# Index cast dropped, one max transpose moved to another PSUM bank and behind head 0, and the copy of v moved between engines

## What was changed

Three things change. The indices of the top 2 experts are no longer copied from unsigned integers to floats by a cast of their own: the comparison that makes the one-hot marks reads the integers directly. Beside it, the scaling of the second layer's gate scores is one `scalar_tensor_tensor` with a broadcast operand where it was a `tensor_scalar` with two column scalars. The second half of the maxima is transposed into the numerator bank `pv[0]` instead of `stage[1]`, and on TensorE it stands behind the scores of head 0 instead of ahead of the projection of k; ACT's copy of it stands behind the exponentials of head 1 instead of ahead of head 0, and the waits that kept `stage[1]` in order move to the stages that follow. In the second layer the copy of v from PSUM to its tile moves from VectorE to ACT, where the first layer has it already. The deleted declarations of the float index tile and of its semaphore are left out below.

```diff
--- before
+++ after
...
@@ -440,6 +439,7 @@
...
         pv = [ctx.enter_context(nc.psum_tensor(f"a{layer}_pv{n}", [P, 512], F32)) for n in range(2)]
+        max_bank = (stage[0], pv[0])
 
@@ -908,13 +907,6 @@
...
 
-            def evac_v(i):
-                b, p = i.at(1), i.par(1)
-                dve.wait_ge(v_done, b + 1)
-                need(dve, pv_done, (b - 1) * GROUPS)
-                nc.vector.tensor_copy(v_ones[p][:].rearrange("p (n w) -> p n w", w=VW)[:, :, 0:HD],
-                                      stage[1][:].rearrange("p (n w) -> p n w", w=HD)).then_inc(v_ready, 1)
-
             def turned_lo(i, out, bank, hi_done, ready):
@@ -974,7 +966,8 @@
...
                 for c in range(TC):
-                    last = nc.vector.tensor_scalar(gate_scores[:, c, :], raw_scores[:, c, :], proj_rnorm[:, c:c + 1], temp_recip[:, 0:1], ALU.mult, ALU.mult)
+                    last = nc.vector.scalar_tensor_tensor(out=gate_scores[:, c, :], in0=raw_scores[:, c, :], scalar=proj_rnorm[:, c:c + 1],
+                                                          in1=temp_recip[:, 0:1].to_broadcast((P, E)), op0=ALU.mult, op1=ALU.mult)
                 last.then_inc(scores_ready, 1)
@@ -991,16 +984,12 @@
...
 
-            def index_to_float(i):
-                dve.wait_ge(index_done, i.at(-2) + 1)
-                nc.vector.tensor_copy(top_index_f[:].rearrange("p k c -> p c k"), top_index[:, :, 0:2]).then_inc(index_f_done, 1)
-
             def mark_chosen(i):
                 b = i.at(-2)
-                dve.wait_ge(index_f_done, b + 1)
-                nc.vector.tensor_tensor(one_hot[:].rearrange("p k c e -> p (k c) e"),
-                                        expert_iota[:].unsqueeze(1).to_broadcast((P, 2 * TC, E)),
-                                        top_index_f[:].rearrange("p k c -> p (k c)").unsqueeze(2).to_broadcast((P, 2 * TC, E)),
+                dve.wait_ge(index_done, b + 1)
+                nc.vector.tensor_tensor(one_hot[:],
+                                        expert_iota[:].unsqueeze(1).unsqueeze(1).to_broadcast((P, 2, TC, E)),
+                                        top_index[:, :, 0:2].rearrange("p c k -> p k c").unsqueeze(3).to_broadcast((P, 2, TC, E)),
                                         ALU.is_equal).then_inc(one_hot_done, 1)
@@ -1087,16 +1076,12 @@
...
                         pick_index(i)
-                    if h == GATE_AT + 4 and i.has(-2):
-                        index_to_float(i)
                     if h == O_AT + 1 and i.has(-1):
...
                         route_stats(i)
-                    if not causal and h == V_AT + 1 and i.has(1):
-                        evac_v(i)
                     if h == O_AT + 3 and i.has(-1):
@@ -1240,7 +1225,7 @@
...
                 turned = max_t[half][p]
-                nc.scalar.activation(turned[:], stage[half][0:MP * HH, 0:S // 2].bitcast(BF16), ACT.Copy).then_inc(max_t_ready, 1)
+                nc.scalar.activation(turned[:], max_bank[half][0:MP * HH, 0:S // 2].bitcast(BF16), ACT.Copy).then_inc(max_t_ready, 1)
                 act.wait_ge(max_t_ready, 2 * b + half + 1)
@@ -1309,15 +1294,15 @@
...
                     evac_q(i)
-                if i.has(0):
-                    stack_max(i, 0, 1)
                 if causal and i.has(2):
...
                         exponentials(i, h)
-                    if causal and h == V_AT + 1 and i.has(1):
+                    if h == V_AT + 1 and i.has(1):
                         evac_v(i)
+                    if h == 1 and i.has(0):
+                        stack_max(i, 0, 1)
                     if h == 1 and i.has(2):
@@ -1434,7 +1419,7 @@
...
                 wait_apart(pe, max_ready, 2 * i.at(d) + half + 1, consts_ready, N_READY)
-                turned = stage[half][0:MP * HH, 0:S // 2].bitcast(BF16)
+                turned = max_bank[half][0:MP * HH, 0:S // 2].bitcast(BF16)
                 for c in range(TC):
@@ -1448,13 +1433,7 @@
...
             def turn_max_late(i):
-                need(pe, ctx_t_ready, i.upto(2))
-                if soft:
-                    need(pe, sh_added, i.upto(-3))
-                else:
-                    need(pe, counted, i.upto(-3))
-                need(pe, v_ready, i.upto(0))
-                need(pe, x_updated, i.at(-1))
+                need(pe, heads_turned, 2 * i.at(0) - 1)
                 turn_max(i, 0, 1)
@@ -1466,7 +1445,8 @@
...
                 need(pe, r_xn_t_ready, b + 1)
-                need(pe, max_t_ready, 2 * i.upto(0))
+                need(pe, ctx_t_ready, i.upto(2))
+                need(pe, v_ready, i.upto(0))
                 if soft:
@@ -1594,6 +1575,7 @@
...
                     pe.wait_ge(v_ready, b + 1)
+                    pe.wait_ge(max_t_ready, 2 * b + 2)
                 if g % 2 == 0:
@@ -1613,8 +1595,6 @@
...
                     mix_group(i, -1, GROUPS - 1)
-                if i.has(0):
-                    turn_max_late(i)
                 if i.has(2):
@@ -1622,6 +1602,8 @@
...
                         score_head_t(i, h)
+                        if h == 0:
+                            turn_max_late(i)
                         if h % GH == 1 and h > GH:
```

More of the change, by code:

```diff
@@ L374, in layer_phase @@
         top_index = rsb("top_index", [P, TC, E], U32)
-        top_index_f = rsb("top_index_f", [P, 2, TC])
         below_top = rsb("below_top", [P, TC, E])
@@ L529, in layer_phase @@
         exps_done = rsem("exps_done")
-        index_f_done = rsem("index_f_done")
         one_hot_done = rsem("one_hot_done")
```

## The program it belongs to

```python
x = x + tanh(g_xattn[0]) * L0_xattn(_layernorm(x), ctx, ctx, ...)     # masked towards the future
x = x + tanh(g_ffn[0])   * L0_ffn(_layernorm(x), ...)                 # softmax gate, top 2, shared expert
x = x + tanh(g_xattn[1]) * L1_xattn(_layernorm(x), ctx, ctx, lens, ...)  # keys masked by length
x = x + tanh(g_ffn[1])   * L1_ffn(_layernorm(x), ...)                 # cosine gate, top 2

scores = jnp.einsum('bhsd,bhtd->bhst', qh, kh) * scale
probs = jax.nn.softmax(jnp.where(mask, -jnp.inf, scores), axis=-1)
out = jnp.einsum('bhst,bhtd->bhsd', probs, vh)

topk_v, topk_i = jax.lax.top_k(scores, 2)
comb = (jax.nn.one_hot(topk_i, NUM_EXPERTS) * topk_w[..., None]).sum(axis=1)
```

## Baseline

| | |
|---|---|
| time before, median of 3 runs | 1762.03 us (1760.3 to 1765.21) |
| the profiled execution: its own time, its span | 1762.03 us, 1760.3 us |
| busy: PE, PEld | 81%, 67% |
| busy: DVE, ACT, POOL | 62%, 41%, 43% |
| 100 to 500 us (attention, first layer): PE / DVE busy per 100 us | 85 to 89 us / 72 to 79 us |
| 900 to 1200 us (attention, second layer): PE / DVE busy per 100 us | 81 to 84 us / 85 to 87 us |
| 1400 to 1700 us (experts, second layer): PE / DVE busy per 100 us | 100 us / 55 to 56 us |

### Its profile

The page is one execution under the profiler, slowest core; times in us unless marked ns, Lnnn a source line. Parts: engine busy times, 40 slices in busy tenths (PEclk is TensorE's granted clock), DMA queues, the critical chain, the costliest instruction groups (busy, mean ns, idle before and its releaser), DMA issues. The chain is left out here.

```text
span 1760.3 us, 38352 instructions
## 1 busy us (share of the span) xinstructions
PE 1418.2 (81%) x11681; PEld 1170.6 (67%) x11682; DVE 1094.9 (62%) x3633; ACT 713.2 (41%) x1549; POOL 758.9 (43%) x662
## 2 busy tenths in 40 slices
PE   3798888888873677854888888878746999999997
PEld 3576767677652566634565555655425999999997
DVE  4587786867762343322788988887655455556543
ACT  2354545454431111102365555555422445444543
POOL 4334444444233555543234444444237245445422
PEclk9999999999986999985899999999877999999998
DMA  2433333333215566652334333332234424344322
GB/s 87 103 96 104 96 101 98 101 94 94 72 45 173 105 121 112 120 80 71 99 100 116 93 109 98 104 105 72 70 121 140 97 47 95 84 95 96 90 41 42
DMA packets 209178, 166.64 MB, mean 95 GB/s; under 512 B 21622, under 2 KB 201624, under 8 KB 208792
## 3 DMA queue, kind: packets, MB, share of 16 engines
q1 hardware_dynamic: 179480, 124.46, 25.4%
q0 software_dynamic: 28416, 40.03, 12.2%
q10 hardware_dynamic: 1152, 0.52, 0.1%
HBM read 63.27 MB, written 50.51 MB: 65 GB/s over the span
## 5 line engine op out<-in xcount | busy, mean ns | idle before, releaser
L1808 POOL DMA_INDIRECT out_rows<-e_y,e_token x68 | 110.6, 1626 | 227.5 <-DVE e_y L1864 207.7
L933 DVE TENSOR_REDUCE a_row_max<-a_scores 128x2 f32<-128x512 f32 x256 | 171.1, 681 | 41.8 <-PE a_scores L1570 40.5
L1890 ACT ACTIVATE e_h<-e_h,t_up_bias 128x256 f32<-128x256 f32 x272 | 110.3, 444 | 211.8 <-PE e_h L1926 211.0
L1265 ACT ACTIVATE s_w_rows<-a_scores_t 128x384 f32<-128x384 f32 (+1 forms) x256 | 137.6, 547 | 110.0 <-PE a_scores_t L1588 59.0
L1265 ACT ACTIVATE a_probs<-a_scores_t 128x384 f32<-128x384 f32 (+1 forms) x256 | 135.9, 546 | 112.5 <-PE a_scores_t L1588 62.6
L766 POOL DMA_INDIRECT routed_rows_dram<-r_rows,r_slot x128 | 128.0, 1000 | 94.5 <-issue 60.6
L1941 PE MATMUL e_y_bank<-e_down_hi,e_hidden_hi 128*128 128x256 f32 x544 | 158.3, 291 | 5.3 <-DVE e_hidden_lo L1837 5.3
L1808 POOL DMA_INDIRECT x_mid_dram<-e_y,e_token x76 | 118.7, 1562 | 90.1 <-DVE e_y L1864 51.9
L1926 PE MATMUL e_h<-e_xs_hi,e_up_hi 128*128 128x256 f32 x544 | 154.3, 284 | 2.2 <-DVE e_xs_lo L1829 1.9
L1941 PE MATMUL e_y_bank<-s_k_stack,e_hidden_hi 128*128 128x256 f32 x544 | 154.0, 283 | 0.0
L1926 PE MATMUL e_h<-e_xs_lo,e_up_hi 128*128 128x256 f32 x544 | 153.5, 282 | 0.0
(11 more groups left out here) (267 smaller groups left out, 4228.2 us busy)
## 6 DMA issues: line engine op xcount, KB each, us to landing
s_q_stack<-a_parts SPq DMA_DIRECT2D x384, 64.0 KB
s_k_stack<-a_parts SPq DMA_DIRECT2D x384, 64.0 KB
e_xs_rows<-routed_rows_dram SPq DMA_DIRECT2D x76, 258.0 KB
a_ctx_rows<-in_ctx SPq DMA_DIRECT2D x32, 256.0 KB, 3.5
t_up<-in_L_ffn_W SPq DMA_DIRECT2D x8, 1024.0 KB
t_down<-in_L_ffn_W SPq DMA_DIRECT2D x8, 1024.0 KB
x_rows<-in_x SPq DMA_DIRECT2D x16, 256.0 KB, 3.4
x_mid_dram<-x_rows SPq DMA_DIRECT2D x16, 256.0 KB
```

The costliest lines, as they stand in the source:

```text
L933: nc.vector.reduce_max(row_max[:, :, h], bank[:].rearrange("p (c t) -> p c t", c=TC), AX_X).then_inc(maxed, 1)
L1265: nc.scalar.activation(probs[h % NP][:, 0:width], scores_t[h % 2][:, 0:width], ACT.Exp).then_inc(probs_ready, 1)
L1808: pool.indirect_dma_start(out=x_acc, out_offset=bass.IndirectOffsetOnAxis(ap=token[p][:, c:c + 1], axis=0), in_=y[p][:, c, :], in_offset=N ...
L1890: nc.scalar.activation(out, h_bank[g][:, at:at + TS], act_func, bias=routed.up_bias[:, bass.ds(e * FC + fc, 1)]).then_inc(hidden_ready, 1)
```

## A guess before measuring

VectorE was taken as the fuller engine in the second layer, TensorE in the first. Gains of 42 us (14 steps of 3) and 10 us (15 of 0.7) sum to 52: 1762 - 52 = 1710 us, range 1688 to 1737.

## Timing with the edit

Change in run time: +0.64%.

The changed kernel takes 1771.71 us (median of 11 runs, 1765.82 to 1778.42) beside 1761.26 us for the kernel before on the same chips: the ratio is 1.0064, with a 95% interval of 1.0045 to 1.0082. By the medians it is slower by 10.45 us, where 52 us less were forecast.

A forecast was written before the change was run, and what follows sets the result against it.

The forecast's parts named there:

- TensorE no longer sits 1.72 us (second layer) or 1.37 us (first layer) ahead of the transpose: At a step's start: TensorE's wait goes; the first layer counts 0.7 us in 15 steps, 10 us.
- 3 us of 3.9 in a step: Second layer: VectorE's four pieces give 3.9 us; 3 us counted as TensorE's waits come sooner, 42 us over 14 full steps.
- VectorE's 1.16 us ahead of k: Second layer's step: VectorE's waiting for k goes because TensorE projects k sooner, counted as 1.2 us.
- The cast's 1.7 us: Second layer's step: the cast, held until POOL's subtraction ends, goes; mean 1.68 us over 13 steps, counted as 1.7.
- The copy of v, moved to ACT, gives 0.6 us: Second layer's step: VectorE's 0.68 us copy goes to half-idle ACT, about 0.6 us net of overlap.
- the scaling of the gate scores 0.4: Second layer's step: two scalings of tiny rows, 0.85 us beside a POOL operation, shrink to about 0.4; 0.4 us counted.
- the sum: Both attention phases: 42 us from the second layer and 10 us from the first, 52 us; expert phases unchanged.
- The other side: Both layers: the outcome if ACT's later copy holds TensorE and POOL's hold only moves, about 1775 us; slower had chance 0.03.
- ACT's later copy of the maxima: Ahead of the first mixing and second eight heads, it might hold TensorE some 2 us in each step of both layers.
- POOL's hold: On VectorE: the wait for POOL might only move to the next VectorE operation; part of the 1775 us case.

## Looking back

### Why the prediction was wrong

The prediction was 1710 us, 52 us less than before; the kernel became 10 us slower. **The main cause is the move of the maxima's transpose behind head 0: alone it took 1791.1 us beside 1768.06 (ratio 1.0143), because it joins two short waits of TensorE at each step's start into one of 2.5 to 3.1 us, behind which the granted clock falls to 1.2 GHz.** The rest of the change alone gained 11 us (1756.66 us, ratio 0.9941).

- *TensorE no longer sits 1.72 us (second layer) or 1.37 us (first layer) ahead of the transpose, so its work comes sooner.* This is the step that failed. The wait went, but nothing behind it came sooner: VectorE was still turning and scaling the heads of the batch before, and took no row maximum in that time. TensorE ran two heads ahead and then waited for head 0's row maxima. With the move alone, a step of the second layer at full clock took 28.57 us, as before (28.47). The prediction took such waits for a discount on the gain (3 us of 3.9 in a step); with the slower clock they were more than the whole of it.
- *VectorE's 1.16 us ahead of k are a wait for the projection of k.* So the profile's row names it, but before the change the projection ended at 1102.15 us, 0.1 us after VectorE had become free, and VectorE began only at 1103.19. What was late was the signal of its end: TensorE's completions reach the other engines late while POOL issues its indirect stores at the end of a step. Made about 2 us earlier against these stores, the projection was seen 2.77 us after its end where it had been 0.88, and VectorE idled 0.93 us in the step after the change. With the stores moved to the SP queue the delay was 0.01 us and the pause gone.
- *The cast's 1.7 us go, because the comparison behind it ran beside POOL unharmed.* The comparison had never stood beside POOL's subtraction, since the cast ahead of it waited until that was over. Put in the cast's place it took 1.73 us on average, and 0.225 us one head later. The Trainium skill, "SBUF — State Buffer", section "SBUF: two separate sides", says that an operation of VectorE with two inputs in SBUF and one of GpSimd that reads SBUF exclude each other for a whole instruction; the trace agrees, with a comparison that starts 0.45 us after the subtraction and ends 0.06 us after it.
- *The copy of v, moved to ACT, gives 0.6 us, the scaling of the gate scores 0.4.* Right in kind, and near in size: the copy had taken 0.68 us a step, and the two scalings fell from 0.85 us to 0.57 on average. With these parts (and the cast) changed alone, the second layer's step at full clock fell from 28.47 to 27.60 us, 0.87 us where 3 us had been counted for the whole change.
- *What the sum left out is the clock.* Before, the last ten steps of the first layer had a mean clock of 0.94 or 1.00; after, the last seven had 0.89 and took 30.5 us or more, where steps at full clock had taken 28.4 to 28.7. In the second layer nine steps of ten now have a slow stretch, four before. In the step shown it falls on the projection for the gate (2.93 us for 1.95), and VectorE waits 2.70 us for the scores behind it, 1.50 before; over the layer's steps a multiplication of that projection took 534 ns for 439. Twenty multiplications of no use put into the merged wait brought the changed kernel from 1.0064 times the time before down to 0.9901. The Trainium skill, "TensorE: Matmul & The Clock Gate", section "HAM oscillation — how this bites in real kernels", tells of a kernel in which a wait in every pass of a loop lets the clock fall every time. The steps here agree: 1.00 ahead of the wait, 0.50 behind it.
- *The other side was priced at 1775 us, through ACT's later copy of the maxima and POOL's hold passing to the next operation of VectorE.* That 1775 us lies near the 1771.71 us measured is luck. The second half came true, in the comparison's 1.73 us. Of the first, no wait of TensorE for the copy is in the trace; ACT itself idled some 0.8 us behind the copy in a step. The time was lost at TensorE's clock.

Open: why POOL's indirect stores hold TensorE's completions back. That they do is shown for the second layer by taking them away; in the first layer completions come up to 4.2 us late beside such stores, but taking them away was not tried there.

### What to carry to other kernels

Before counting a wait of TensorE as a gain, look at what the consumer of its work does in that time: where it is busy until later, the wait only moves, and two short waits that become one long one can cost more than both, through the clock behind it, and more yet where the slow stretch falls on work that another engine waits for. When the first of several operations is seen to wait for another engine, ask whether the next in line would wait in its place; here dropping the cast handed the wait on, and moving the comparison one head later ended it (0.225 us). And a row of idle time with a matmul as its releaser doesn't say that the matmul was late: compare its end with the waiter's start.

### What the runs showed of the hardware

While POOL issued indirect stores (four in a step, about 1 us each), TensorE's completions reached the other engines up to 2.9 us late in the second layer and 4.2 us in the first, several of them then within 0.2 us; with transfers of the same size from the SP queue instead the delay in the second layer was 0.01 us.

Of the clock: work of no use, 20 multiplications of 256 columns in each step, made a kernel faster by 1.6% against the same kernel without it (0.9901 to 1.0064 times the time before), and 1.7 us less of VectorE's busy time in each step of the second layer gained nothing, with a mean clock there of 0.88 to 0.94 in nine of ten steps. A slow stretch of the clock in the projection of k left a step at 28.43 us, beside 28.47 without one; with one in the projection for the gate, in the kernel with the maxima's move alone, a step took 30.3 us, beside 28.57 without one.
